# A quarter of the destination slots written through TensorE instead of by scattered DMA

## The diff under test

Of the four columns of a step three are still scattered. For the fourth VectorE makes two arrays: a one-hot of the tile of each edge (128 x 392) and a one-hot of its slot (128 x 128) that holds a code, 128 times (row number + 1) plus the lane, where it would hold 1. TensorE multiplies them and sums the products of the 49 steps in one PSUM bank; each slot has one edge at most, so the bank holds the codes of a quarter of the edges. At the end VectorE decodes the bank and adds row and lane to the table that comes back from DRAM. To free the bank the prefix counts of both sides share one, with their steps drawn apart; to free memory some buffers are shared and the ring `e1_t` has three buffers where it had four.

```diff
-        e1_t = ring("e1_t", 4, [P, G * P])
+        e1_t = ring("e1_t", 3, [P, G * P])
...
-        prefix = {"dst": psum[:, 6, 0:NT], "src": psum[:, 7, 0:NT]}
+        prefix = psum[:, 6, 0:NT]
+        table_ps = psum[:, 7, 0:NT]
+        SCATTERED = G - 1
...
                     pool.wait_ge(placed, k + 1)
-                    for u in range(G):
+                    for u in range(SCATTERED):
...
+                def fill_slots(k):
+                    pe.wait_ge(slot_coded, k + 1)
+                    pe.matmul(table_ps, coded_slot[k % 2][:, :], hot_tile[k % 2][:, :], start=(k == 0),
+                              stop=(k == K - 1)).then_inc(slot_added, 1)
...
-                in_order(K, [(5, embed), (1, turn), (2, first), (4, tally_src)])
+                in_order(K, [(5, embed), (1, turn), (2, first), (4, tally_src), (4, fill_slots)])
...
+                def code_slots(k):
+                    n = G * k + SCATTERED
+                    wait(dve, slot_added, k - 1)
+                    if k == 0:
+                        dve.wait_ge(coded_ready, 1)
+                    dve.wait_ge(ranked, n + 1)
+                    dve.tensor_scalar(hot_tile[k % 2][:, :], keys["dst"][:, 0:NT], tile["dst"][:, n:n + 1], None, ALU.is_equal)
+                    dve.tensor_scalar(coded_slot[k % 2][:, :], keys["dst"][:, 0:P], rank[:, n:n + 1], numbers[:, n:n + 1],
+                                      ALU.is_equal, ALU.mult).then_inc(slot_coded, 1)
+
+                def decode_slots():
+                    dve.wait_ge(slot_added, K)
+                    dve.tensor_copy(code[:, :], table_ps).then_inc(decoded, 1)
+                    dve.tensor_scalar(filled[:, :], table_ps, float(P), None, ALU.is_ge).then_inc(decoded, 1)
...
                 in_order(K, [(0, read_rank), (0, place), (1, invert), (1, factors), (0, take_stats), (0, aggregate),
-                             (0, src_side), (0, between)])
+                             (0, code_slots), (0, src_side), (0, between)])
+                decode_slots()
                 dve.wait_ge(slots_in, 16)
-                dve.tensor_copy(lane_of[:, :], both[:, :, 0])
-                dve.tensor_copy(row_of[:, :], both[:, :, 1])
+                dve.tensor_tensor(lane_of[:, :], both[:, :, 0], lane_shift[:, :], ALU.add)
+                dve.tensor_tensor(row_of[:, :], both[:, :, 1], row_shift[:, :], ALU.add)
```

More of the change, by code:

```diff
@@ L190, in edge_stage @@
         places = sb("places_dst", [P, EC], I32)
[L191 to L194, removed]
+        numbers = sb("entry_numbers", [P, EC])
+        hot_tile = ring("hot_tile", 2, [P, NT])
+        coded_slot = ring("coded_slot", 2, [P, P])
+        code = sb("slot_code", [P, NT], I32)
+        filled = sb("slot_filled", [P, NT])
+        lane_code = sb("slot_lane", [P, NT], I32)
+        row_code = sb("slot_row", [P, NT], I32)
+        lane_shift = sb("slot_lane_shift", [P, NT])
+        row_shift = sb("slot_row_shift", [P, NT])
+        both = empty
+        over, running = sb("over", [P, NT]), sb("running", [P, NT])
+        below = ring("below", 2, [P, NT])
         nth = {s: sb(f"nth_{s}", [P, 2]) for s in SIDES}
@@ L260, in edge_stage @@
         counts_kept = sem("counts_kept")
+        coded_ready = sem("coded_ready")
+        slot_coded = sem("slot_coded")
+        slot_added = sem("slot_added")
+        decoded = sem("decoded")
         ranked = sem("ranked_dst")
@@ L334, in _ @@
                 for side in SIDES:
-                    sp.wait_ge(listed[side], 5)
+                    sp.wait_ge(listed[side], 6)
                     sp.dma_start(e["tiles"][side].rearrange("(g p) w -> p (g w)", p=P), nth_i[side][:, :],
                                  allow_slow_non_contiguous=True).then_inc(list_out, 16)
-                sp.wait_ge(scattered, 16 * EC)
+                sp.wait_ge(scattered, 16 * SCATTERED * K)
+                sp.wait_ge(empty_out, 32)
                 sp.dma_start(both[:, :, :].rearrange("p t w -> p (t w)"),
@@ L368, in _ @@
                 pool.iota(entry["dst"][:, :, 1], [[1, EC]], base=0, channel_multiplier=EC).then_inc(made, 1)
+                pool.iota(numbers[:, :], [[P, EC]], base=P, channel_multiplier=P * EC,
+                          allow_small_or_imprecise_dtypes=True).then_inc(made, 1)
                 pool.iota(e["lane"][:, :], [[P, 2]], base=0, channel_multiplier=1,
@@ L383, in scatter @@
                         pool.wait_ge(empty_out, 32)
-                        pool.wait_ge(made, 10)
+                        pool.wait_ge(made, 11)
                     pool.wait_ge(placed, k + 1)
-                    for u in range(G):
+                    for u in range(SCATTERED):
                         n = G * k + u
@@ L393, in _ @@
                 in_order(K, [(0, gather), (R - 1, scatter)])
-                pool.wait_ge(scattered, 16 * EC)
+                pool.wait_ge(scattered, 16 * SCATTERED * K)
             @block.tensor
@@ L402, in tally_up, with spread_earlier, spread_total @@
                               stop=(h % EC == EC - 1)).then_inc(hot_used, 1)
[L404 to L407, removed]
+                def spread_earlier(side):
+                    pe.wait_ge(held_ready, SIDES.index(side) + 1)
+                    pe.matmul(prefix, before[:, :], held[side][:, :], start=True, stop=True).then_inc(counts_done, 1)
+                def spread_total(side):
+                    if side == "src":
+                        pe.wait_ge(counts_kept, 3)
                     pe.matmul(tally[side], ones16[:, :], held[side][:, :], start=True, stop=True).then_inc(counts_done, 1)
+                def fill_slots(k):
+                    pe.wait_ge(slot_coded, k + 1)
+                    pe.matmul(table_ps, coded_slot[k % 2][:, :], hot_tile[k % 2][:, :], start=(k == 0),
+                              stop=(k == K - 1)).then_inc(slot_added, 1)
                 def tally_src(k):
@@ L415, in tally_src @@
                     if EC <= S * k < EC + S:
-                        spread("src")
+                        spread_earlier("src")
+                    if EC + S <= S * k < EC + 2 * S:
+                        spread_total("src")
                 def turn(k):
@@ L441, in embed @@
                         to = emb_ps[k % 2][:, u // 2, u % 2 * D:(u % 2 + 1) * D]
-                        pe.matmul(to, e1_t[k % 4][:, u * P:(u + 1) * P], joined[:, :], start=False, stop=True,
+                        pe.matmul(to, e1_t[k % 3][:, u * P:(u + 1) * P], joined[:, :], start=False, stop=True,
                                   skip_group_check=True)
@@ L461, in _ @@
                     tally_up(h)
-                spread("dst")
-                in_order(K, [(5, embed), (1, turn), (2, first), (4, tally_src)])
+                spread_earlier("dst")
+                spread_total("dst")
+                in_order(K, [(5, embed), (1, turn), (2, first), (4, tally_src), (4, fill_slots)])
             @block.scalar
@@ L494, in e1_out @@
                 def e1_out(k):
-                    wait(act, emb_done, k - 3)
+                    wait(act, emb_done, k - 2)
                     act.wait_ge(e1_done, k + 1)
-                    act.activation(e1_t[k % 4][:, :], e1_ps[:, :], ACT.Relu).then_inc(e1_ready, 1)
+                    act.activation(e1_t[k % 3][:, :], e1_ps[:, :], ACT.Relu).then_inc(e1_ready, 1)
                 def root(k):
@@ L559, in one_hot, with keep_earlier, keep_total @@
                                       ALU.is_equal).then_inc(hot_made, 1)
[L561 to L564, removed]
+                def keep_earlier(side):
+                    dve.wait_ge(counts_done, 2 * SIDES.index(side) + 1)
+                    dve.tensor_copy(pre[side][:, 0:NT], prefix).then_inc(counts_kept, 1)
+                def keep_total(side):
+                    dve.wait_ge(counts_done, 2 * SIDES.index(side) + 2)
                     dve.tensor_copy(total[side][:, :], tally[side]).then_inc(counts_kept, 1)
@@ L570, in list_crowded @@
                     dve.wait_ge(counts_kept, 2 * (n + 1))
-                    dve.tensor_scalar(over[side][:, :], total[side][:, :], float(P), None, ALU.is_gt).then_inc(done, 1)
+                    if side == "src":
+                        dve.wait_ge(listed["dst"], 6)
+                    dve.tensor_scalar(over[:, :], total[side][:, :], float(P), None, ALU.is_gt).then_inc(done, 1)
                     dve.wait_ge(done, 1)
-                    dve.tensor_tensor_scan(running[side][:, :], over[side][:, :], over[side][:, :], 0.0, ALU.add,
+                    dve.tensor_tensor_scan(running[:, :], over[:, :], over[:, :], 0.0, ALU.add,
                                            ALU.bypass).then_inc(done, 1)
                     dve.wait_ge(done, 2)
-                    dve.tensor_copy(e["count"][side][:, :], running[side][:, NT - 1:NT])
+                    dve.tensor_copy(e["count"][side][:, :], running[:, NT - 1:NT]).then_inc(done, 1)
                     for g in range(2):
```

(27 more changed lines are left out.)

## The computation

```
h   = relu(layernorm(x))
e   = (relu(raw @ ew1 + eb1) @ ew2 + eb2) * (clip(attr[:, :1], 0, 1) + 0.01)
msg = relu(h[src] + e @ lew + leb)                  # 25000 x 256
agg = segment_sum(msg, dst, 50000)
h1  = layernorm((h + agg) @ w1 + b1) * ln_g + ln_b
x1  = x + relu(h1) @ w2 + b2
# two mean-aggregating layers over the same edges (sum over src) follow
```

## Baseline

| what | value |
|---|---|
| time, median of 3 runs | 3043.68 us (3041.69 to 3047.65) |
| profiled execution | 3045.25 us, span 3043.4 us |
| granted TensorE clock, mean | 0.945 |
| busy over the span: PE, DVE, ACT, POOL | 89%, 80%, 77%, 63% |
| from 228 to 304 us, of 76.0 us: PE, DVE, ACT, POOL | 54.97, 61.78, 50.03, 58.33 us busy, PE clock 0.84 |
| steps that VectorE has placed by 140, 200, 260, 320, 380, 440, 500 us (the first at 87) | 7, 14, 22, 29, 37, 46, 49 |

### One profiled run, no edit

The page is one execution under the profiler, slowest core; times in us unless marked ns, Lnnn a source line. Parts: engine busy times, 40 slices in busy tenths (PEclk is TensorE's granted clock), DMA queues, the critical chain, the costliest instruction groups (busy, mean ns, idle before and its releaser), DMA issues. The chain is left out here.

```text
span 3043.4 us, 57819 instructions
## 1 busy us (share of the span) xinstructions
PE 2707.6 (89%) x15007; PEld 2226.3 (73%) x15009; DVE 2435.1 (80%) x8469; ACT 2334.6 (77%) x5452; POOL 1921.9 (63%) x1812
## 2 busy tenths in 40 slices
PE   5677661699999999999999699999999799999997
PEld 2344431588888888888888588888887588888886
DVE  7878860477777777777777588888888599999998
ACT  0466661488888888888888488888888488888888
POOL 7777777655555555555553566666663688888883
PEclk8888785799999999999999899999999799999999
DMA  5233331245445445455454466666664589888886
GB/s 148 79 121 123 112 124 44 91 161 167 162 159 167 161 162 166 159 164 165 160 165 140 143 206 208 201 202 201 203 205 154 181 285 286 282 285 282 284 284 215
DMA packets 315653, 548.22 MB, mean 180 GB/s; under 512 B 80377, under 2 KB 83238, under 8 KB 315201
## 3 DMA queue, kind: packets, MB, share of 16 engines
q1 hardware_dynamic: 233654, 438.90, 43.7%
q0 software_dynamic: 78400, 103.31, 12.1%
q10 hardware_dynamic: 3274, 2.32, 0.3%
HBM read 389.65 MB, written 231.70 MB: 204 GB/s over the span
## 5 line engine op out<-in xcount | busy, mean ns | idle before, releaser
L1321 POOL DMA_INDIRECT C_nb<-rows,row_of_src x392 | 506.5, 1292 | 120.3 <-issue 105.5
L1321 POOL DMA_INDIRECT B_nb<-rows,row_of_src x392 | 395.3, 1008 | 227.1 <-PE psum L1335 156.5
L1025 POOL DMA_INDIRECT mb<-rows,row_of_dst x392 | 398.9, 1018 | 128.0 <-issue 120.1
L1032 POOL DMA_INDIRECT slots_src<-entry_src,places_src x196 | 200.0, 1020 | 387.0 <-DVE places_src L1210 384.0
L1064 PE MATMUL psum<-w_sb,ht 128*128 128x256 f32 x1568 | 394.6, 381 | 0.0
L1356 PE MATMUL psum<-wt_sb,C_ht 128*128 128x256 f32 x1568 | 392.8, 380 | 0.0
L1356 PE MATMUL psum<-wt_sb,B_ht 128*128 128x256 f32 x1568 | 392.8, 380 | 0.0
L1082 PE MATMUL psum<-w_sb,r 128*128 128x256 f32 x1568 | 371.1, 380 | 3.3 <-ACT r L1125 3.3
L1082 PEld LDWEIGHTS psum<-w_sb,r 128*128 128x128 f32 x1568 | 283.0, 190 | 34.2 <-ACT r L1125 3.8
L1064 PEld LDWEIGHTS psum<-w_sb,ht 128*128 128x128 f32 x1568 | 270.4, 192 | 43.7 <-issue 0.3
L1356 PEld LDWEIGHTS psum<-wt_sb,C_ht 128*128 128x128 f32 x1568 | 267.5, 191 | 45.5
(11 more groups left out here) (234 smaller groups left out, 7152.4 us busy)
## 6 DMA issues: line engine op xcount, KB each, us to landing
xb<-in_x_dram SPq DMA_DIRECT2D x195, 256.0 KB, 2.8
x_rows<-x1b SPq DMA_DIRECT2D x195, 256.0 KB
rows<-h2b SPq DMA_DIRECT2D x195, 256.0 KB
B_hb<-rows SPq DMA_DIRECT2D x195, 256.0 KB, 4.4
rows<-B_y SPq DMA_DIRECT2D x195, 256.0 KB, 3.2
C_hb<-rows SPq DMA_DIRECT2D x195, 256.0 KB, 4.2
C_xb<-x_rows SPq DMA_DIRECT2D x195, 256.0 KB, 3.8
out_dram<-C_res SPq DMA_DIRECT2D x195, 256.0 KB, 4.4
```

The lines of the kernel that those rows point to most:

```text
L1025: pool.indirect_dma_start(out=mb[k % MR][:, j, :], out_offset=None, in_=msg_rows, in_offset=bass.IndirectOffsetOnAxis(ap=row_of[:, 2 * k + ...
L1032: pool.indirect_dma_start(out=slots, out_offset=bass.IndirectOffsetOnAxis(ap=places[:, n:n + 1], axis=0), in_=entry[:, n, :], in_offset=No ...
L1321: pool.indirect_dma_start(out=nb[k % R][:, j, 0:D], out_offset=None, in_=table, in_offset=bass.IndirectOffsetOnAxis(ap=row_of[:, 2 * k + j ...
```

## Forecast, written ahead of the run

GpSimd's queue was taken to end the edge stage: 49 scatters fewer free 63 to 66 us, VectorE's nearly level end loses part, decoding adds about 2 us. Of 50 to 63 us it took 54, giving 2990 us, range 2977 to 3010.

## Measured

The kernel now needs 1.8% less time.

The kernel takes 2989.39 us (median of 4 runs, 2986.92 to 2990.85) against 3042.88 us before (4 runs): a ratio of 0.9821, 95% interval 0.9803 to 0.9838, which is 53.5 us less. The profiled execution has a span of 2988.0 us against 3043.4, 55.4 us less.

What follows compares the result with a forecast made beforehand.

Steps and rivals of the forecast that it cites:

- The mechanism it named: Edge stage: GpSimd's queue sets the end; removing 49 scatters takes 63 to 66 us from it, last scatter about 474 us.
- its 1.29 us: GpSimd's queue, edge stage: cost of one scatter without the idle time before the first ones; 1.34 us with it.
- VectorE as the new limit: End of edge stage: VectorE's last step at 455 to 475 us, about level with GpSimd's last scatter, loses part of the gain.
- that wait: VectorE's steps: waiting for TensorE, 2.45 us in one instance, takes up some of the 0.6 to 0.7 us new work.
- 6.5 were forecast: VectorE's last edge-stage steps: some 6.5 us each without the wait for the gathers, new work included.
- 0.77 us: TensorE's added fp32 product of 392 columns in the edge stage: about 0.77 us, from 0.50 us for 256.
- The strongest way to the other side: VectorE, ScalarE, TensorE ring: over 2 us longer a step, messages end later than scatters did, about 3065 us; slower: chance 0.03.
- The later stages: Stages after the edge stage: left as they are, no gain or loss counted.

## Looking back

### Why the prediction came out, and which step of it missed

The prediction was 2990 us, with a range of 2977 to 3010; the kernel takes 2989.39 us. The mechanism it named is the one that acts, but one of its steps was wrong. That the time came out to within a microsecond is luck: the loss that it took off for the wrong step is nearly the size of another one, which its sum did not have.

- **The main cause: the queue of GpSimd ends the edge stage, and 49 of its instructions are gone.** In this stage it issues 196 gathers and had 196 scatters to issue, 1.29 us apart at the end. The change takes away 49, 63 us by that spacing. (The prediction got its 1.29 us by leaving out the idle time before the first scatters; by the groups that gives (201.2 + 59.4) / 196 = 1.33 us. The 1.29 is the spacing of scatters that nothing delays: 0.98 us and 0.30 of idle time, 1.28 to 1.29 us from start to start.) With these scatters left out and nothing put in their place the kernel took 2982.3 us, 61.8 us less than the 3044.1 of the kernel before on that chip. With all scatters kept and all the new work added, save the final addition to the table, it took 3049.1 us, 5.0 us more. So the gain is the removal, and the new work by itself only costs.

- **The step that missed: VectorE as the new limit.** The prediction let VectorE place its last step at 455 to 475 us, level with the last scatter, and lost a part of the gain there. VectorE placed it at 429.9 us, and the last scatter went out at 485.1. In the kernel before, VectorE waited for TensorE 43.4 us in all, and the prediction let that wait take up only some of the new work. The two one-hots are 36.6 us (49 steps of 406 + 340 ns), and the wait fell by 37.0 us, to 6.4: as much as the new work takes. In the last steps, without waits for the gathers, a step took 5.7 to 6.1 us (for instance from 363.4 to 369.1 us) where 6.5 were forecast; the kernel before has steps of 5.1 to 5.2 us without such waits, to which the new work adds 0.7.

- **What took the 10 us in its place: the queue itself.** The last scatter moved by 52.7 us, not by 63.2. The queue waits 12.9 us for VectorE and ScalarE where it had waited 6.7, most of it around the first scatters, where the first gathers had long been issued; and after these its issues take 25.4 us in sum over their bare 0.95 and 0.98 us where it was 19.4, while its first gathers ended 1.6 us earlier. 6.2 + 6.0 - 1.6 = 10.6 us, of 10.5. Not all of this comes from the new work: with the scatters left out alone the waits were 15.7 us, and their longer part came around the first scatters, which the queue reached 4.1 us earlier there than in the kernel before.

- **The price of the new work on the queue is that of VectorE's one-hots.** With the scatters left out, the one-hots alone brought the time from 2982.3 to 2990.5 us. Made twice in the whole change, they brought it from 2989.4 to 2997.6. Both steps are 8.2 us, for 36.9 and 37.4 us of VectorE time. That the two agree so well is chance: each is the difference of two medians of four runs, which spread over 3.5 to 5.7 us; the profiled executions have the last scatter 3.2 and 8.9 us later, and beside all 196 scatters the whole new work cost 5.0 us. TensorE's product and the decoding cost nothing that shows: 2990.5 us without them, 2989.4 with them. The product was priced from a wrong reading, which so did no harm: 0.77 us was scaled from one instruction of 0.50 us, but the trace has two for each fp32 product (392 for 196), 155.6 / 196 = 0.79 us of busy time for 256 columns, or 1.2 us for 392. It measured 0.83 us, while TensorE's clock was higher.

- **The strongest way to the other side did not come.** It was a ring of VectorE, ScalarE and TensorE longer by over 2 us a step, for 3065 us. The last message was out 38 us before the last scatter. The smaller ring of `e1_t` and the shared bank were not undone by themselves; in the kernel with the scatters left out and nothing in their place they were in, and it was the fastest.

- **The later stages** were left as they are in the sum. In the profiled executions 52.9 us are there when the next stage begins, of the 55.4 us by which the spans differ; the other 2.5 us were not traced to a cause.

Left open is why TensorE's clock is higher with the change, and with it how much of the fallen wait is the clock's. The granted clock from 228 to 304 us was 0.84 before, a mean of stretches at 1.2 and 2.4 GHz, with TensorE busy 54.97 of 76 us; it was 0.93 with the one-hots without the product and 1.00, all at 2.4 GHz, with the whole change, busy 59.09 us. So part of the rise came without the product, and the wait was 15.1 us there, but the one-hots changed VectorE's order and its load together. It bears on no time here: with the scatters left out alone the clock was 0.84 and the wait 43.1 us as before, and that kernel was the fastest.

### What to carry to other kernels

Where one queue issues hundreds of small transfers and the trace shows nothing but "issue" between them, count its instructions: taking one away was worth about its bare spacing here (61.8 us for 49 at 1.29 us), and other engines' work that does the same beside it was nearly free, since they finished earlier. Take something off the gain for what that work does to the queue itself, 5 to 8 us of 61.8 here, and find it by three runs: removal alone, added work alone, added work twice. A wait that an engine off the path already has is room for new work in front of it.

### What the runs showed of the hardware that was not expected

- VectorE's one-hots make GpSimd's DMA instructions dearer. A gather that began in a run of VectorE's one-hots took 1.91 us instead of 0.95 and ended 0.12 us after the run. Of the issues that were over 0.07 us too long between 95 and 430 us and ended next behind the one-hots of the counts, 8 of 11 did so by 0.11 to 0.13 us with the whole change, and 16 of 21 with the one-hots without the product. The sum of such excess went from 21.6 us with the removal alone to 25.4 with the whole change and 31.8 with the one-hots made twice. The Trainium skill's page "SBUF — State Buffer" (section "A bandwidth-pool intuition that's wrong (but worth ruling out)") has GpSimd's DMA, beside a VectorE `tensor_copy`, wait for a shared port that VectorE holds, "blocked until DVE-end + ~115 ns"; the 0.12 us here agree. That the shared port is the cause here too was not tested.
- That excess is not only the one-hots'. Most of the long issues ended just behind one of VectorE's rank passes (some 52 of 81 with the whole change, 31 of 51 before, in the same window), which the change did not touch. Of the 73 issues of the whole change that were at most 0.02 us too long, 5 did.
- Single gathers took 3.4 to 5.0 us, one or two in each execution before 70 us (the longest is one of 5.01 us at 65.17 us in the kernel before). They did not move the start of the scatters: the first went out at 87.5 to 89.6 us in all six profiled executions, and the queue waited 2.5 to 7.0 us for VectorE just before it.
